# Loads of a two-layer block's last stage issued among the experts' tiles, and its first four output halves computed in two passes

## What was changed

SyncE calls `final_first_sp(sp, i)` in each expert tile's turn, after the load for tile i + 2 and before the stores of tile i. At i = 2 it loads wp_0. At the last tile it loads the first y block, once block 20's up projections are done, and then wp_1, once those of block 21 are done. yT_all0 moves to the first 32 KB a partition of the weight buffers (slot 0, last read by block 20) and wp_1 to the second 32 KB (slot 1, last read by block 21). PE no longer waits at fence 8: it drains, signals and goes on; the other engines keep the fence. For its first four halves PE does the 16 matmuls with wp_0 for all four, into pb[0] to pb[3], waits for wp_1, and does the 16 others for all four. From the fifth half on the order is that of before.

```diff
--- before.py
+++ after.py
@@ -1827,12 +1827,12 @@
             if i + 2 < NTILE:
                 sp.wait_ge(e_t, 6 * (i + 1))
                 load_tile(i + 2)
+            final_first_sp(sp, i)
             for j in range(3):
                 r = i * 3 + j
                 sp.wait_ge(e_ev, 32 + 2 * r + 2)
                 sp.dma_start(y_dram[i * TS + j * 128:i * TS + (j + 1) * 128, :],
                              yrow[r % 4][:]).then_inc(e_y[r % 4], 16)
-        final_first_sp(sp)
         for r in range(4):
             sp.wait_ge(e_y[r], 16 * ((NTILE * 3 + 3 - r) // 4))
         for r in range(3):
@@ -1939,9 +1939,9 @@
 
 
     wpb = [Region(x0_end, top.at).tile("wp_0", [128, 16 * D], BF16),
-           Region(x0_base, x0_end).tile("wp_1", [128, 16 * D], BF16)]
+           Region(x0_base + 32 * 1024, x0_end).tile("wp_1", [128, 16 * D], BF16)]
     R = top.rest()
-    yT_all = [Region(x0_base + 32 * 1024, x0_end).tile("yT_all0", [128, 32 * 512], BF16),
+    yT_all = [Region(x0_base, x0_end).tile("yT_all0", [128, 32 * 512], BF16),
               R.tile("yT_all1", [128, 32 * 512], BF16)]
     xo = [R.tile(f"xo_{i}", [128, D], F32) for i in range(4)]
     gy = [[R.tile(f"gy_{j}_{i}", [128, D], F32) for i in range(3)] for j in range(2)]
@@ -1964,14 +1964,17 @@
                          bass.AP(ydram[d].tensor, tb * 512, [[T, 128], [128 * T, 16], [1, 512]])
                          ).then_inc(o_y[tb % 2], 16)
 
-    def final_first_sp(sp):
-
-        sp.wait_ge(e_b, 32)
-        load_wp_sp(sp, 0)
-        sp.wait_ge(e_b, 8 * (NBLK - 1))
-        load_wp_sp(sp, 1)
-        sp.wait_ge(e_b, 8 * NBLK)
-        load_y_sp(sp, 0)
+    def final_first_sp(sp, i):
+
+
+        if i == 2:
+            sp.wait_ge(e_b, 32)
+            load_wp_sp(sp, 0)
+        elif i == NTILE - 1:
+            sp.wait_ge(e_b, 8 * (NBLK - 1))
+            load_y_sp(sp, 0)
+            sp.wait_ge(e_b, 8 * NBLK)
+            load_wp_sp(sp, 1)
 
     def final_sp(sp):
         def load_x(tt):
@@ -2005,22 +2008,32 @@
                                      ).then_inc(o_gy[tt % 3], 16)
 
     def final_pe(pe):
-        for tt in range(NTT):
-            tb = tt // 4
-            if tt % 4 == 0:
+        def half(n, d):
+
+            tt, dh = n // 2, n % 2
+            for m in range(16):
+                at = (16 * d + m) * 512 + tt % 4 * 128
+                i = pe.matmul(pb[n % 4][:], yT_all[tt // 4 % 2][:, at:at + 128],
+                              wpb[d][:, m * D + dh * 512:m * D + (dh + 1) * 512],
+                              start=(d == 0 and m == 0), stop=(d == 1 and m == 15))
+            if d == 1:
+                i.then_inc(o_mm, 1)
+
+
+        pe.wait_ge(o_wp[0], 16 * 25)
+        pe.wait_ge(o_y[0], 64 * 16 + 32)
+        for n in range(4):
+            half(n, 0)
+        pe.wait_ge(o_wp[1], 16 * 17)
+        for n in range(4):
+            half(n, 1)
+        for n in range(4, 2 * NTT):
+            tb = n // 8
+            if n % 8 == 0:
                 pe.wait_ge(o_y[tb % 2], 64 * 16 + 32 * (tb // 2 + 1))
-            for dh in range(2):
-                n = tt * 2 + dh
-                if n >= 4:
-                    pe.wait_ge(o_ev, n - 3)
-                for m in range(32):
-                    if n == 0 and m % 16 == 0:
-                        pe.wait_ge(o_wp[m // 16], 16 * 25 if m == 0 else 16 * 17)
-                    at = m * 512 + tt % 4 * 128
-                    i = pe.matmul(pb[n % 4][:], yT_all[tb % 2][:, at:at + 128],
-                                  wpb[m // 16][:, m % 16 * D + dh * 512:m % 16 * D + (dh + 1) * 512],
-                                  start=(m == 0), stop=(m == 31))
-                i.then_inc(o_mm, 1)
+            pe.wait_ge(o_ev, n - 3)
+            half(n, 0)
+            half(n, 1)
 
     def final_dve(v):
         for tt in range(NTT):
@@ -2060,7 +2073,8 @@
             mamba_pe(pe, None, 1)
             fence(pe, "pe", 7)
             moe_pe(pe)
-            fence(pe, "pe", 8)
+
+            pe.drain().then_inc(done["pe"], 1)
             final_pe(pe)
 
         @block.vector
```

## What the kernel has to compute

```python
# y_d: gated, normalised output of the scan in direction d, [2048, 2048]
out = concat([y_fwd @ Wout_fwd.T, y_bwd @ Wout_bwd.T], -1) @ proj_W.T + proj_b
routed = swiglu(x[rows of expert e], w1[e], w3[e], w2[e])      # per expert
ffn = shared_swiglu(x) + sum_k top_scores[k] * routed[slot_k]
x = x + residual + out + ffn
```

## The kernel as it stood

| | us |
|---|---|
| median of 3 runs | 4041.82 (4041.41 to 4046.14) |
| profiled execution | 4045.88 |
| span of its slowest core, core 0 | 4044.3 |
| spans of the other cores | 3976.9 to 4024.5 |
| PE busy, core 0 | 3307.3 (82%) |
| DVE / ACT / POOL busy | 1396.5 / 1552.9 / 441.9 |
| matmuls of the last stage (L2020), busy | 223.4 |
| idle of PE ahead of them, released by the y block's load | 54.6 |
| DMA queues, share of 16 engines | 36.4% (software), 23.3% (hardware) |

### Its profile

How to read it: one execution, slowest core, us unless ns; L and a number is a source line. 1 busy time by engine, 2 the same in 40 slices (tenths; PEclk the granted TensorE clock), 3 DMA queues, 4 the chain that set the end, 5 groups by cost and what they waited for, 6 DMA issues and landing times.

```text
span 4044.3 us, 66700 instructions; the slowest of 8 cores (3976.9 to 4044.3 us)
## 1 busy us (share of the span) xinstructions
PE 3307.3 (82%) x23020; PEld 1740.9 (43%) x23020; DVE 1396.5 (35%) x2152; ACT 1552.9 (38%) x3377; POOL 441.9 (11%) x577
## 2 busy tenths in 40 slices
PE   3988888999998249996777699747689899999499
PEld 1444444444443225553334355423334555555244
DVE  4311111134545722224555122247722222222122
ACT  3487888621120513334656333347721122222000
POOL 1450000010010331001000000000000000000011
PEclk9998999999999569997989899878889999999799
DMA  6489999134453154647776356565453677775763
GB/s 155 128 100 113 113 113 109 21 58 79 68 80 58 68 168 127 147 132 183 178 175 173 73 131 148 142 175 156 132 172 123 229 258 258 255 253 188 255 204 140
DMA packets 337375, 590.06 MB, mean 146 GB/s; under 512 B 87072, under 2 KB 232096, under 8 KB 320416
## 3 DMA queue, kind: packets, MB, share of 16 engines
q0 software_dynamic: 62512, 284.87, 36.4%
q1 hardware_dynamic: 274544, 300.92, 23.3%
HBM read 554.66 MB, written 223.61 MB: 192 GB/s over the span
## 4 chain that ended last, share of the span: by engine, by line
PE 67%; DMA 11%; ACT 7%; issue 5%; DVE 5%; SPq 2%; POOL 1%; POOLq 1%; another core or an unknown queue 1%; DVEq 1%; ACTq 0%
PE pb L1871 12%; PE pb L1105 6%; PE pb L1885 6%; PE pb L2020 6%; PE pb L897 5%; PE pb L1093 5%; PE pb L885 5%; DMA ydram<-yT 4%; PE pb L680 3%; PE pb L1128 3%; PE pb L695 2%; PE pb L655 2%; ACT L L1455 2%; PE pb L1613 2%; PE pb L737 1%
## 5 line engine op out<-in xcount | busy, mean ns | idle before, releaser
L804 ACT ACTIVATE Ebuf<-pb 128x512 bf16<-128x512 f32 x1024 | 512.5, 694 | 173.8 <-PE pb L680 172.3
L1898 ACT ACTIVATE moe_s<-pb 128x384 bf16<-128x384 f32 (+1 forms) x176 | 89.7, 509 | 614.2 <-PE pb L1871 548.7
L1455 ACT ACTIVATE L<-pb,lbias 128x128 bf16<-128x128 f32 x1024 | 278.8, 390 | 48.4 <-PE pb L1372 47.5
L2020 PE MATMUL pb<-wp,yT_all 128*128 128x512 bf16 x1024 | 223.4, 382 | 54.6 <-DMA yT_all<-ydram 54.6
L1093 PE MATMUL pb<-wzb,xn 128*128 128x512 bf16 x1024 | 250.9, 390 | 19.6 <-DMA wzb<-wz 19.2
L1105 PE MATMUL pb<-xn,wxb 128*128 128x512 bf16 x1152 | 256.5, 381 | 6.3 <-ACT raw L1203 6.3
L680 PE MATMUL pb<-q,k 64*128 64x512 bf16 x1024 | 243.9, 395 | 15.2 <-ACT Ebuf L804 9.0
L1885 PE MATMUL pb<-w2s,ge 128*128 128x512 bf16 x1120 | 245.2, 379 | 4.1 <-DVE ge L1919 4.0
L1919 DVE TENSOR_TENSOR ge<-moe_s,pb 128x384 bf16<-128x384 bf16 (+1 forms) x176 | 101.7, 578 | 388.7 <-PE pb L1871 388.7
L655 PE MATMUL pb<-xn,wqb 128*128 128x512 bf16 x512 | 197.3, 406 | 45.2 <-DMA wqb<-wqk 41.1
L695 PEld LDWEIGHTS pb<-vall,Ebuf 128*128 128x128 bf16 x4096 | 197.2, 100 | 79.0 <-issue 31.6
(11 more groups left out here) (255 smaller groups left out, 4820.3 us busy)
## 6 DMA issues: line engine op xcount, KB each, us to landing
w_bf<-w POOLq DMA_DIRECT2D x48, 1024.0 KB, 116.4
yexp<-yrow SPq DMA_DIRECT2D x54, 512.0 KB
wfcb<-wfc POOLq DMA_DIRECT2D x64, 256.0 KB, 3.9
wpjb<-wproj POOLq DMA_DIRECT2D x16, 1024.0 KB, 8.3
zs<-zst SPq DMA_DIRECT2D x128, 128.0 KB
xs<-xs_stage SPq DMA_DIRECT2D x64, 256.0 KB, 3.4
xw<-xw_stage SPq DMA_DIRECT2D x64, 256.0 KB, 4.1
xd<-xD_stage SPq DMA_DIRECT2D x64, 256.0 KB, 4.4
```

What stands on the lines that cost most here:

```text
L804: a.activation(Ebuf[h][s % 4][:], SC[h][s % 2][:], AF.Exp, bias=-12.0, scale=0.125).then_inc(a_exp, 1)
L1455: m = a.activation(Lb[n % 2][:, (i * 4 + h) * 128:(i * 4 + h + 1) * 128], B1[u % 2][:, h * 128:(h + 1) * 128], AF.Exp, bias=lbias[d][:, kk ...
L2020: i = pe.matmul(pb[n % 4][:], yT_all[tb % 2][:, at:at + 128], wpb[m // 16][:, m % 16 * D + dh * 512:m % 16 * D + (dh + 1) * 512], start=(m ...
```

## Measured

The kernel now needs 1.3% less time.

The changed kernel takes 3980.64 us (median of 6 runs, 3975.76 to 3995.05), and by the comparison on one chip 0.9865 of the time before (95% interval 0.9847 to 0.9883): 47 to 62 us less on 4042. The profiled execution took 3982.18 us; the slowest core was core 6 with 3980.6, the others 3925.8 to 3964.2.

The account below looks back on a forecast made before the run. TensorE was taken to set the time where the change acts: 54.5 us of gap plus 4.5 of clock less 3.5 for two allowances, 55.5 us off 4041.8, gives 3986.3 us; predicted 3986, range 3979 to 3997.

Parts of the forecast that it names:

- The gap: Last down projection's end to last stage's first matmul: TensorE's 54.5 us standstill goes once the three big loads are queued earlier.
- wp_1 in the first pass: Last stage's start: wp_1 lands at 3775 to 3782, the first pass keeps PE busy until 3776.2; gap 0 to 5 us.
- x and the gathers behind the fence: Second pass's end, near 3790: x and gathers, queued behind fence and last stores, should be near; 0 to 5 us allowed.
- wp_0 at tile 2: Experts' tiles: wp_0, loaded some 500 us earlier, meets a DMA share of 0.77; the two weight buffers should hide it.
- The clock: Last stage, 223.3 us against 218.8 at 213.7 ns: its low-clock start goes with the gap, 4.5 us more gained.
- The sum: Whole kernel: 54.5 + 4.5 − 3.5 for the two allowances = 55.5 us off 4041.8, so 3986.3 us.
- The way to the other side: wp_0 starves experts' weights 30.6 us, wp_1 with stores and gathers holds PE 33: 63.6 instead of 3.5, 4046.4 us; slower 0.02.

## Afterwards

### Why the prediction was right

Forecast: 3986 us (3979 to 3997), from a sum of 55.5 us off. Measured: 3980.64 us, 0.9865 of before (0.9847 to 0.9883). The direction, the main mechanism and the range held; single terms of the sum were off.

**Main cause.** TensorE stood still for 50 to 57 us on every core between the experts and the last stage, waiting for 12 MB of weights and activations that SyncE queued only behind the last stores. The change queues them while the experts' tiles run, and the wait is gone: 0.36 us are left on the slowest core. With the early loads alone (fence and single pass as before) the stretch from the last up projection's last w1 matmul to the end fell from 294.6 to 249.1 us (medians of the cores), 45.5 of the 56.2 us that the whole change gives (238.4 us). With the loads put back behind the last stores, and all else as changed, it was 280.0 us, 41.6 more than with the change. The other parts finish what the loads begin: putting PE's fence back cost 11.9 us, putting the single pass back 0 to 2.6 us.

**The gap: 54.5 us, forecast to go.** It went wholly but for 0.36 us. That follows from the order of issue: on the slowest core the first y block is queued at 3724.35, 31.3 us ahead of the first matmul that reads it, and its two parts take 10.5 and 17.2 us to land.

**wp_1 in the first pass: 0 to 5 us allowed.** This is the wait for the second weight after the four groups of matmuls with the first. It cost 0. The forecast took landings of 24.1 and 30.6 us from loads that had to share the queues with each other; behind a y block that had landed wp_1 took 18.9 us on the slowest core and 14.0 to 15.7 us on four others. For the same reason the two passes, forecast to hide it, hide almost nothing: with one pass again PE waited 2.3 us for wp_1 on one of the four cores read, and 0.2 us or nothing on the others.

**x and the gathers behind the fence: 0 to 5 us allowed.** DVE needs x and the experts' gathered rows, both issued only after the fence between the two stages, before it can empty PE's first PSUM bank. They cost 0, but narrowly: DVE freed that bank 1.0 us before PE needed it on the slowest core, 1.4 to 5.0 us on the others. How near this is was shown by loading wp_0 in the last tile's turn: PE's first matmul was not late at all, yet the fence opened later and PE then stood 3.8 to 5.1 us for DVE; with the low clock that followed on three of four cores this cost 6.4 us at the median.
The Trainium skill, DMA: Bandwidth & Descriptors, section "Queues, rings and completion order", says that descriptors are consumed in ring order on each DMA engine. By that rule the last stores, issued on SyncE's queue behind wp_1, are held back by it. The traces of the changed kernel agree: on the slowest core wp_1, issued at 3743.95, lands 18.9 us later at 3762.9, and SyncE, which waits for the stores, is through the fence at 3767.2, 4.3 us later; on the four other cores where its landing was read (14.0 to 15.7 us) this lag is 4.3 to 5.6 us.

**wp_0 at tile 2: forecast to be hidden.** It was. It raised the DMA share to 0.99 and took 45.3 us to land on the slowest core (32.3 to 50.2 on the others), longer than the 30.6 us by which the forecast feared that it might starve the experts' weights. But from the first to the last w1 matmul of the tiles the fastest core took 605.1 us with it and 605.1 without, the slowest 614.2 and 614.3; the two slots of weights absorbed it.

**The clock: 4.5 us forecast, 2.3 measured.** This term was mis-sized by a factor of two. The last stage shortened from 223.1 to 220.8 us. The forecast took the full-speed pace from a window of 50 us that counted 234 matmuls, 213.7 ns each; a window counts in those that straddle its ends, and at 215.8 ns only 231.7 fit into 50 us. From the first to the last start the pace at the full clock is 220.8 us over 1023, 215.8 ns. In the kernel before, the windows at the start of the last stage show the loss (length, busy (x instructions) of PE, PEld, DVE, ACT, POOL, PEclk, DMA share, GB/s):

```profile
3812.00:3817.00 5.00, 0.00 (x0) 0.00 (x0) 0.00 (x0) 0.00 (x0) 0.00 (x0) 0.50 1.06 402
3817.00:3822.00 5.00, 4.90 (x13) 1.79 (x14) 2.57 (x2) 0.00 (x0) 0.00 (x0) 0.53 1.05 396
3822.00:3827.00 5.00, 5.00 (x25) 2.29 (x24) 0.46 (x1) 0.00 (x0) 0.00 (x0) 1.00 1.08 374
```

After its idle time PE has half the clock (0.50 of 2.4 GHz, the level of 1.2), does 13 matmuls in 5 us, and then 25 in the next 5 at the full clock. In the timeline of this stretch the weight loads of those first matmuls start 426 ns apart (ten steps from 3817.48 to 3821.74).
The Trainium skill, TensorE: Matmul & The Clock Gate, section "Wait — 56ns, not 53.3ns?", gives 215.7 ns from start to start for 512 columns at the full clock and 426.7 at half; the traces agree with 215.8 and 426.

**The sum.** 55.5 us forecast; on the slowest cores of the two profiled executions 294.8 − 238.4 = 56.4 us measured behind the last up projection: 54.6 of gap and 2.3 of clock, less 0.4 us of issue and rounding. Two errors in the sum partly cancelled, which was luck: 3.5 us set aside for wp_1 and the gathers that were not needed, and 2.2 us of clock that were not there. The forecast did not work out the 3.5: the middles of two allowances of 0 to 5 us add up to 5.0. The ratio of 0.9865 stands for 54.6 us off 4041.82. The medians of the runs, 4041.82 and 3980.64, differ by 61.2 us, at the upper end of the interval of 47 to 62 us, and the spans of the two profiled executions, 4044.3 and 3980.6, by 63.7 us, of which 7.3 lie ahead of the stretch measured here. The last up projection's last w1 matmul starts at 3749.5 us on the slowest core before and 3742.2 after, but in the kernels with the loads put back and with the early loads alone, with the same code up to the experts, it started as late as 3759.6 and 3756.3. Such differences between executions and cores are not shown to come from the change.

**The way to the other side.** A slower kernel needed wp_0 to starve the experts and wp_1 with the stores and gathers to hold PE for 33 us. Neither happened: the tiles took 605.1 us in both kernels on their fastest cores, PE started the last stage after 0.36 us, and no wait for wp_1 or for DVE's first bank stands in the changed kernel's profile.

### What to carry to other kernels

When an engine stands still at a stage's border, read which transfer ends the wait and when it was issued: a load whose source is ready and whose buffer is free some tiles earlier belongs in the issuing engine's program at that point, not behind the last store. Map the next stage's buffers onto the current stage's in the order in which they come free. Then look for the next chain: once PE's wait for weights is gone, the fence, the gathers behind it and the first freed PSUM bank were 1.0 us from holding it here, and loading wp_0 in the last tile's turn, in the same queue ahead of the last stores, moved that fence by about 7 us.

### What was not expected of the hardware

The clock's price after a gap hardly depended on its length from 7.7 us on. With gaps of 7.7 to 12.8 us (early loads alone) the last stage took 222.1 to 223.5 us from first to last matmul, and with gaps of 50 to 57 us (kernel before) 222.4 to 223.4, against 220.8 without one: 1.3 to 2.7 us in all these cases. A stop of 3.8 us inside the stage, with wp_0 loaded last, cost 4.0 us, so hardly more than itself, and stops of 4.5 to 5.1 us cost 6.3 to 6.7.

SyncE's own issue time grows with what it has just queued: with the change the two parts of the first y block took 4.5 us to issue behind two stores, and those of the second y block 14.5 us behind four loads of x; in the kernel before, the first y block took 24.4 us behind wp_0 and wp_1. So instructions that come later in its program, the loads of x among them, are late before their transfer begins, and so is the fence, at which SyncE arrives only after these issues: GpSimd's first gather behind it started at 3795.85. So the late fence of the kernel before came in part from the loads' order, too. Core 0's timeline before, and the row of the second y block on core 6 with the change:

```profile
3763.81 6.40 SPq L1957 DMA_DIRECT2D wp<-wp  x2
3770.30 24.39 SPq L1963 DMA_DIRECT2D yT_all<-ydram  x2
3795.38 17.22 SPq L1980 DMA_DIRECT2D xo<-x_stash  x4
3795.85 0.94 POOL L2003 DMA_INDIRECT gy<-yexp,slots  x1 [98.29 <-SPq L185]
```

```profile
3768.95 14.50 SPq L1963 DMA_DIRECT2D yT_all<-ydram  x2
```
